# Sort of graph edges: chunk flags made two supertiles ahead by GpSimd and ScalarE, VectorE's order changed

### What does this kernel compute?

```python
x = x + _L0_gnn_ref(relu(layernorm(x)), edge_index, weight)     # segment_sum over edge[0]
x = x + _L1_gnn_ref(relu(layernorm(x)), edge_index, edge_attr_4, ...)
# _L1_gnn_ref:
    m = concatenate([h[src], h[dst], edge_attr], -1)
    m = _bn_relu(m @ Wm1 + bm1, gm1, betm1)
    msg = _bn_relu(m @ Wm2 + bm2, gm2, betm2)
    aggr = segment_sum(msg, src, num_segments=N)
    u = _bn_relu(concatenate([h, aggr], -1) @ Wu1 + bu1, gu1, betu1)
    out = _bn_relu(u @ Wu2 + bu2, gu2, betu2)
```

### What does the change do?

- The flags of supertile s+2 are made in three steps: GpSimd writes the difference chunk number minus edge's chunk into `B` (after the scatter of s-1), ScalarE squares it in place and then takes relu(1 - x). `before` (rank inside the partition) and the attributes' pieces stay on VectorE.
- VectorE's order within a supertile: the segment one-hots and the copy-out now come right after `OHL`, then `before` and attributes of s+1, then the destinations (`ANC`, `STEP`, `hit3`).
- ScalarE makes 10 of 26 segment one-hots instead of 8.
- `gpos` is double; `l_f` and the zeros of the scan lie in PSUM. TensorE's order is place(s), ranks(s+2) instead of ranks(s+1), place(s).
- Some buffers of the preparation share memory with others (left out below).

```diff
@@ -382,37 +382,48 @@
-        sel, seg_f, l_f = take(J), [take(J) for _ in range(2)], take(J)
+        sel, seg_f = take(J), [take(J) for _ in range(2)]
...
-        ACTD = 8
+        ACTD = 10
...
-        n8, gpos = take(NC), take(NC)
+        n8, gpos = take(NC), [take(NC) for _ in range(2)]
...
+        l_f = ps[:, 2560:2560 + J]
+        zps = ps[:, 2560 + J:2561 + J].to_broadcast([P, NC])
...
+        b_free = two("bfree")
+        s_z, b_sub, b_sq, e_done = sem("so_z"), sem("so_bsub"), sem("so_bsq"), sem("so_edone")
...
+                v.memset(ps[:, 2560 + J:2561 + J], 0.0)
...
@@ -554,13 +567,6 @@
                     need(count[0])
                     v.sem_inc(s_c, -count[0])
                     count[0] = 0
-
-                def flags(b, s):
-
-                    n = go(v.tensor_tensor(B3[b], iota_b[:, 0:NC].unsqueeze(1).to_broadcast([P, J, NC]),
-                                           S[:, ds(s * J, J)].unsqueeze(2).to_broadcast([P, J, NC]), ALU.is_equal))
-                    need(n)
-                    v.sem_inc(b_rdy, 1)
 
                 def before(b, s):
 
@@ -609,21 +615,17 @@
                     need(go(v.tensor_scalar(n_i, n_all, float(L - 1), None, ALU.add)))
                     need(go(v.tensor_scalar(n_i, n_i, 3, 3, ALU.logical_shift_right, ALU.logical_shift_left)))
                     need(go(v.tensor_copy(n8, n_i)))
-                    inc = go(v.tensor_tensor_scan(INC[:, 1:NC + 1], n8, zc, float(-MID), ALU.add, ALU.add))
-                    need(inc)
+                    need(go(v.tensor_tensor_scan(INC[:, 1:NC + 1], n8, zps, float(-MID), ALU.add, ALU.add)))
                     a2 = go(v.tensor_tensor(A2, INC[:, 0:NC].unsqueeze(1).to_broadcast([P, 2, NC]),
                                             RT[b][:, 0:256].rearrange("p (g c) -> p g c", g=2)[:, :, 0:NC], ALU.add))
-                    ax = go(v.tensor_tensor(ANC[:, 1:NC + 1], gpos, INC[:, 0:NC], ALU.subtract))
+                    go(v.tensor_tensor(gpos[1 - b], gpos[b], n_all, ALU.add))
                     need(a2)
                     n = go(v.tensor_tensor(prod.rearrange("p (g j c) -> p g j c", g=2, j=GJ),
                                            B[b].rearrange("p (g j c) -> p g j c", g=2, j=GJ),
                                            A2.unsqueeze(2).to_broadcast([P, 2, GJ, NC]), ALU.mult))
-                    need(ax)
-                    go(v.tensor_tensor(gpos, gpos, n_all, ALU.add))
-                    step = go(v.tensor_tensor(STEP, ANC[:, 1:NC + 2], ANC[:, 0:NC + 1], ALU.subtract))
                     need(n)
-                    n = go(v.tensor_reduce(sel, prod.rearrange("p (j c) -> p j c", c=NC), AX, ALU.add))
-                    need(n)
+                    v.sem_inc(b_free[b], 1)
+                    need(go(v.tensor_reduce(sel, prod.rearrange("p (j c) -> p j c", c=NC), AX, ALU.add)))
                     need(go(v.tensor_tensor(q_i, sel, wp[b], ALU.add)))
                     sg = go(v.tensor_scalar(sg_i, q_i, 3, None, ALU.arith_shift_right))
                     li = go(v.tensor_scalar(l_i, q_i, L - 1, None, ALU.bitwise_and))
@@ -637,27 +639,26 @@
                     need(go(v.tensor_tensor(OHL[b], iota_b[:, 0:L].unsqueeze(1).to_broadcast([P, J, L]),
                                             l_f.unsqueeze(2).to_broadcast([P, J, L]), ALU.is_equal)))
                     v.sem_inc(l_rdy, 1)
+                    for j in range(J - ACTD):
+                        n = go(v.tensor_scalar(DH[b][:, j * WS:(j + 1) * WS], iota_w, seg_f[b][:, j:j + 1], None, ALU.is_equal))
+                    if not first:
+                        take_out(1 - b)
+                    need(n)
+                    v.sem_inc(d_rdy, 1)
                     if not last:
-                        flags(1 - b, s + 1)
                         before(1 - b, s + 1)
                         attributes(1 - b)
-                    for j in range(J - ACTD):
-                        n = go(v.tensor_scalar(DH[b][:, j * WS:(j + 1) * WS], iota_w, seg_f[b][:, j:j + 1], None, ALU.is_equal))
-                    hits = go(v.tensor_tensor(hit3, INC.unsqueeze(1).to_broadcast([P, NW, NC + 1]),
-                                              g8.unsqueeze(2).to_broadcast([P, NW, NC + 1]), ALU.is_le))
-                    need(n)
-                    v.sem_inc(d_rdy, 1)
-                    need(hits)
+                    need(go(v.tensor_tensor(ANC[:, 1:NC + 1], gpos[b], INC[:, 0:NC], ALU.subtract)))
+                    go(v.tensor_tensor(STEP, ANC[:, 1:NC + 2], ANC[:, 0:NC + 1], ALU.subtract))
+                    need(go(v.tensor_tensor(hit3, INC.unsqueeze(1).to_broadcast([P, NW, NC + 1]),
+                                            g8.unsqueeze(2).to_broadcast([P, NW, NC + 1]), ALU.is_le)))
                     need(go(v.tensor_tensor(hit3, hit3, STEP.unsqueeze(1).to_broadcast([P, NW, NC + 1]), ALU.mult)))
                     need(go(v.tensor_reduce(dsum, hit3, AX, ALU.add)))
-                    if not first:
-                        take_out(1 - b)
                     go(v.tensor_tensor(dest[b], dsum, g8, ALU.add))
                     settle()
 
                 for b in range(2):
                     v.sem_inc(att_free[b], 1)
-                flags(0, 0)
                 before(0, 0)
                 attributes(0)
                 supertile(0, 0, first=True)
@@ -703,12 +704,13 @@
                                          EX[b][:, j * CH * L:(j + 1) * CH * L], start=False, stop=(j == J - 1))
                     m.then_inc(y_rdy, 1)
 
+                t.wait_ge(s_v, 14)
                 ranks(0)
+                ranks(1)
                 with t.Fori(0, NS // 2 - 1) as i:
                     for b in range(2):
-                        ranks(1 - b)
                         place(b)
-                ranks(1)
+                        ranks(b)
                 place(0)
                 place(1)
 
@@ -735,9 +737,20 @@
                         last = a.activation(DH[b][:, j * WS:(j + 1) * WS], apart[b][n], ACT.Relu, scale=-1.0, bias=1.0)
                     last.then_inc(da_rdy, 1)
                     a.sem_inc(s_sq, -ACTD)
-                with a.Fori(0, NS // 2) as i:
+                def flags(b):
+
+                    consume(a, b_sub)
+                    a.activation(B[b], B[b], ACT.Square).then_inc(b_sq, 1)
+                    consume(a, b_sq)
+                    a.activation(B[b], B[b], ACT.Relu, scale=-1.0, bias=1.0).then_inc(b_rdy, 1)
+                flags(0)
+                flags(1)
+                with a.Fori(0, NS // 2 - 1) as i:
                     for b in range(2):
                         segments(b)
+                        flags(b)
+                for b in range(2):
+                    segments(b)
 
             @block.gpsimd
             def _(gp):
@@ -776,13 +789,28 @@
                     for w in range(NW):
                         gp.indirect_dma_start(rec_d, bass.IndirectOffsetOnAxis(ix[b][:, w:w + 1], 0),
                                               stage[b][:, w * L * REC:(w + 1) * L * REC], None).then_inc(scat, 16)
+                def distances(b, s, first=False):
+
+                    if not first:
+                        consume(gp, b_free[b])
+                    gp.tensor_tensor(B3[b], iota_b[:, 0:NC].unsqueeze(1).to_broadcast([P, J, NC]),
+                                     S[:, ds(s * J, J)].unsqueeze(2).to_broadcast([P, J, NC]), ALU.subtract).then_inc(b_sub, 1)
+                gp.wait_ge(s_v, 4)
+                distances(0, 0, first=True)
+                distances(1, 1, first=True)
                 spread(0, 0)
+                distances(0, 2)
                 spread(1, 1)
                 scatter(0, 0)
-                with gp.Fori(1, NS // 2) as i:
+                distances(1, 3)
+                with gp.Fori(1, NS // 2 - 1) as i:
                     for b in range(2):
                         spread(b, i * 2 + b)
                         scatter(1 - b, i * 2 + (b - 1))
+                        distances(b, i * 2 + (b + 2))
+                for s in range(NS - 2, NS):
+                    spread(s % 2, s)
+                    scatter(1 - s % 2, s - 1)
                 scatter(1, NS - 1)
                 gp.wait_ge(scat, 16 * NW * NS)
```

More of the change, by code:

```diff
@@ L401, in build, with take_early @@
         g8, dsum, dest = take(NW), take(NW), [take(NW) for _ in range(2)]
-        zeros = take(J * 4)
+        late = HA[:, 3 * COLS + 2 * JNC:NC * (D + AGW)]
+        zeros = late[:, P:P + J * 4]
         CD = 58
[L404 to L410, removed]
+        idc_i = late[:, P + J * 4:P + J * 4 + TCOL].bitcast(I32)
+        early = [J * WS // 2]
+        def take_early(words, dt=F32):
+            a = big[:, early[0]:early[0] + words]
+            early[0] += words
+            assert early[0] <= J * WS
+            return a if dt == F32 else a.bitcast(dt)
+        over, nthr = take_early(NC), take_early(NC)
+        cnt, tiles, incl, zc = [take_early(NC) for _ in range(4)]
+        tot_i = take_early(NC, I32)
```

(11 more changed lines are left out.)

### What did one profiled run look like?

How to read it: one execution, slowest core, us unless ns; L and a number is a source line. 1 busy time by engine, 2 the same in 40 slices (tenths; PEclk the granted TensorE clock), 3 DMA queues, 4 the chain that set the end, 5 groups by cost and what they waited for, 6 DMA issues and landing times. The chain is left out here.

```text
span 17890.2 us, 194496 instructions
## 1 busy us (share of the span) xinstructions
PE 6508.5 (36%) x49674; PEld 5182.2 (29%) x49675; DVE 9497.1 (53%) x19011; ACT 3316.4 (19%) x6450; POOL 9660.2 (54%) x9968
## 2 busy tenths in 40 slices
PE   0244444442111111111116932222233332248996
PEld 0244444441000000000006831111111111124995
DVE  4899999994333333332327853333333333346775
ACT  1333333331000000000006820000000000025333
POOL 0244444445666666566665736666666666631773
PEclk6666666665555555555558965556666666669998
DMA  2000000002333333333354412222222222266331
GB/s 54 4 6 7 6 6 7 6 7 52 75 75 67 74 78 77 69 74 72 72 66 117 150 53 66 66 66 66 66 67 68 67 68 66 66 114 202 107 106 56
DMA packets 1142327, 1160.53 MB, mean 65 GB/s; under 512 B 688769, under 2 KB 832769, under 8 KB 1142018
## 3 DMA queue, kind: packets, MB, share of 16 engines
q1 hardware_dynamic: 845634, 680.39, 13.6%
q0 software_dynamic: 235008, 248.13, 9.1%
q10 hardware_dynamic: 61632, 231.44, 3.3%
HBM read 872.56 MB, written 286.75 MB: 65 GB/s over the span
## 5 line engine op out<-in xcount | busy, mean ns | idle before, releaser
L1511 POOL DMA_INDIRECT big<-b_d,big x3424 | 3285.4, 960 | 2234.4 <-POOLq L143 1196.6
L1036 POOL DMA_INDIRECT big<-h_d,big x3424 | 3285.0, 959 | 1919.2 <-issue 1120.5
L1097 DVE TENSOR_REDUCE ps<-ps 128x260 f32<-128x780 f32 x856 | 837.8, 979 | 3217.3 <-remote 1487.0
L1078 PE MATMUL ps<-big 128*128 x3424 | 741.3, 373 | 4528.0 <-issue 3254.5
L1638 DVE TENSOR_REDUCE ps<-ps 128x256 f32<-128x768 f32 x856 | 827.6, 967 | 2537.2 <-DVEq L143 1342.4
L1078 PEld LDWEIGHTS ps<-big 128*128 128x128 bf16 x3424 | 441.8, 162 | 4827.3 <-issue 4825.2
L1590 PE MATMUL ps<-big 128*128 x3424 | 608.3, 335 | 2560.8 <-issue 1978.1
L1837 POOL TENSOR_SCALAR big<-iota_f,big 128x128 f32<-128x128 f32 x1498 | 879.4, 607 | 850.0 <-DMA big<-rec_d 541.2
L777 POOL DMA_INDIRECT rec_d<-big x496 | 482.9, 974 | 1513.0 <-POOLq L143 1343.4
L1590 PEld LDWEIGHTS ps<-big 128*128 128x128 bf16 x3424 | 443.1, 160 | 2919.3 <-issue 2919.2
L1572 PE MATMUL ps<-big 128*128 128x512 f32 x856 | 770.6, 1055 | 1156.0 <-PEq L143 950.5
(11 more groups left out here) (399 smaller groups left out, 15561.9 us busy)
## 6 DMA issues: line engine op xcount, KB each, us to landing
big<-e_d SPq DMA_DIRECT2D x428, 512.0 KB, 3.2
rows_d<-big ACTq DMA_DIRECT2D x214, 544.0 KB
big<-rows_d SPq DMA_DIRECT2D x214, 544.0 KB, 3.4
HA<-slots_d SPq DMA_DIRECT2D x214, 512.0 KB
big<-slots_d SPq DMA_DIRECT2D x214, 512.0 KB
e_d<-big ACTq DMA_DIRECT2D x214, 512.0 KB
big<-rec_d SPq DMA_DIRECT2D x860, 64.0 KB, 3.0
big<-h_d,big POOLq DMA_INDIRECT x3424
```

What stands on the lines that cost most here:

```text
L1036: gp.indirect_dma_start(G[g][:, t * ROW:(t + 1) * ROW], None, h0_d, bass.IndirectOffsetOnAxis(idx[g % 2][:, t:t + 1], 0)).then_inc(gath[g] ...
L1078: m = t.matmul(XS[q % 2][:, n, 0:3 * D + 3], OT3[g % 2][:, o, :], T0[:, ds(chunks[o // 2] * TW, 3 * D + 3)], start=True, stop=True)
L1097: v.tensor_reduce(xrow[:, q * QT:(q + 1) * QT, :], XS[q % 2][:, :, 0:3 * D + 3].rearrange("p t (q w) -> p t w q", q=3), AX, ALU.add).then_ ...
L1511: gp.indirect_dma_start(G[g][:, t * D:(t + 1) * D], None, b_d, bass.IndirectOffsetOnAxis(idx[g % 2][:, t:t + 1], 0)).then_inc(gath[g], 16)
```

### How fast was the old version?

| | |
|---|---|
| median of 3 runs | 17887.9 us (17883.95 to 17906.92) |
| the profiled execution's own time, span | 17891.88 us, 17890.2 us |
| mean granted TensorE clock, share of full | 0.643 |
| whole span, busy | PE 6508.5 us, DVE 9497.1, ACT 3316.4, POOL 9660.2 |
| 1000 to 3900 us (inside the sort), busy | PE 1336.86 us, DVE 2653.07, ACT 927.90, POOL 1236.17 |
| the same stretch, granted clock | 0.68 |

### What was expected?

The prediction took VectorE in the sort to bound the kernel: -3.6 + 0.4 + 0.8 = -2.4 us per supertile, times 124 about -300 us, giving 17590 us, range 17440 to 17790.

### What happened to the run time?

The edit cost 0.9% of the run time.

The changed kernel takes 18059.84 us (median of 7 runs, 18034.3 to 18076.38) against 17894.55 us for the kernel before (median of 8 runs). The ratio of the fast runs is 1.009, 95% interval [1.0079, 1.0102]; it leaves out one slow run of the kernel before, which took 19055.83 us where the other seven took 17883.95 to 17913.21 us. The changed kernel is slower by about 165 us, and 300 us faster had been forecast.

What follows compares the result with a forecast made beforehand.

Steps and rivals of the forecast that it cites:

- VectorE binds in the sort: Sort, 124 supertiles of about 28.8 us: VectorE binds, busy 2653 of 2900 us; its per-supertile change times 124 gives the total.
- The flags leave VectorE: VectorE per supertile: 2.84 us of flags, about 0.2 us of waiting and two one-hots (0.54 us) removed, 3.6 us in all.
- Two instructions of VectorE were waiting for GpSimd's products: Two 338-element VectorE operations: about 5.0 of 5.7 us is waiting; afterwards sixteen one-hots are held about 5.4 us, +0.4.
- The subtraction takes 4.4 us: GpSimd, behind each supertile's scatter: subtraction over 2574 elements estimated at 4.4 us, from the products' 1.72 ns per element.
- Its collisions cost 0.8 us per supertile: Near the seam between supertiles: VectorE mostly reads PSUM there, so GpSimd's subtraction was charged only 0.8 us for collisions.
- the forecast's own sum of -2.4 us per supertile: VectorE's net per supertile in the sort: -3.6 + 0.4 + 0.8 = -2.4 us, about -300 us over 124.
- The strongest way to end slower: Sort: subtraction holds VectorE for its whole 4.4 us, period 30.0 us, about 18035 us; chance of any slower ending 0.08.
- ScalarE's added load, and TensorE with it, does not bind: Sort: ScalarE rises from 9 to about 17 us per period, TensorE keeps 13.4; neither binds, flags arrive in time.

### Why was the prediction wrong?

The main cause of the loss: GpSimd's new subtraction (4.49 us) runs just when VectorE does an addition of four numbers, and that addition, which needs 0.16 us, takes 4.74 us, since it waits for the subtraction to end. Both read only SBUF. This happens in nearly every supertile: the mean over 96 is 4.60 us, which is 4.44 us of waiting, or about 550 us for 124 supertiles. With nothing changed but the moment of the subtraction, moved beside the product that reads one operand from PSUM, the kernel took 0.9797 (0.9781 to 0.9814) of the time of the kernel before, instead of 1.009 (1.0079 to 1.0102), and the mean period fell from 30.08 to 25.62 us, about the 4.44 us of waiting.

The steps of the prediction:

- **VectorE binds in the sort, and the change of its period per supertile, times 124 supertiles, gives the change in time: right.** The mean period went from 28.55 to 30.08 us; 1.53 times 124 is 190 us, and the sort ended 180 us later (the first big cast behind it starts at 4386.63 instead of 4206.25 us).
- **The flags leave VectorE (2.84 us), and two one-hots with them (0.54 us): right.** The compare is absent after, and the one-hots still stand 0.27 us apart where nothing holds them (twelve in a row took 3.23 us).
- **Two instructions of VectorE were waiting for GpSimd's products, about 5.0 us, and after the change the one-hots wait instead, 0.4 us more: right.** The two short operations fell from 5.73 to 0.85 us, so 4.88 us had been waiting (5.0 had been read from the rows). The 16 one-hots took 9.42 us where 16 times 0.27 is 4.3, so 5.1 us are waiting now (5.4 had been forecast); the wait moved and did not shrink. One one-hot took 1332 ns, another 4482, the others about 341. The Trainium skill, "SBUF — State Buffer", section "Who interferes with whom", says that VectorE and GpSimd share one pair of SBUF ports, that a VectorE instruction in a two-port mode contends with GpSimd for it, and that whoever comes second blocks for the whole of the other's instruction. The trace agrees on the length of the block, with 4482 ns on one one-hot beside a GpSimd product of 4.44 us; in which mode the one-hot ran it does not show. On who is blocked the recorded starts do not always agree: the addition of four numbers was recorded as starting 0.23 us ahead of the subtraction and was the one that waited. Whether the recorded start is the moment at which the ports are taken, no run here shows.
- **The subtraction takes 4.4 us, by a rate read from GpSimd's products: right,** it took 4.50 us (mean of 96).
- **Its collisions cost 0.8 us per supertile, since most of what VectorE does at the seam reads PSUM: wrong, and this step alone turned the sign.** It cost 4.44 us, and with 4.4 in the place of 0.8 the forecast's own sum of -2.4 us per supertile becomes +1.2. The charge averaged over the mix of VectorE's work as if a long instruction on GpSimd took a share of it. But it needs only one instruction on VectorE that works purely from SBUF and is no reduce, however short, and the rest of VectorE's list stands behind it. The subtraction starts at a fixed moment, right behind the fourth indirect DMA, and the addition was starting then (2522.68 against 2522.91 us in one period). It was no accident of that one instruction either: with the addition's second operand in PSUM, it passed in 0.16 us and the shift of 99 integers behind it took 4.08 us instead of 0.21; the time was 1.0036 of before, against 1.009. The same section of the Trainium skill says that a VectorE instruction with two SBUF inputs contends with a GpSimd instruction that reads SBUF, that `tensor_scalar` can contend too, and that `tensor_reduce` on this chip never does. The runs agree: the addition and the shift were held, and a reduce of 2574 elements kept its 2.83 us beside the subtraction, as did the product with an operand in PSUM (2.84 us).
- **The strongest way to end slower, that the subtraction holds VectorE for all of its 4.4 us (30.0 us a period, 18035 us): this is what happened.** All ways to end slower together had been given a chance of 0.08. It should have been the base case, for in the kernel before an operation of 338 elements already took 4.41 us beside a GpSimd product, and 0.34 us in the changed kernel, where no product runs beside it.
- **ScalarE's added load, and TensorE with it, does not bind: right.** ScalarE was busy 1555 of 2900 us, TensorE 1259. With the subtraction moved it was 1758 of 2900 us and the period still fell to 25.6 us.

With the terms as measured (flags, two one-hots, the old wait of the two short operations, the new wait of the one-hots, the wait for the subtraction) the sum is -2.84 - 0.54 - 4.88 + 5.13 + 4.44 = +1.31 us, against 1.53 in the mean period. One cast of 104 elements grew by 0.25 us, about what is missing; its rows before and after (1000 to 3900 us, the last numbers are busy us, mean ns and idle us before):

```profile
L582 DVE CAST big<-big 128x104 bf16<-128x104 f32 x101 | 20.6, 204 | 0.0
L588 DVE CAST big<-big 128x104 bf16<-128x104 f32 x96 | 43.2, 450 | 0.0
```

After, it stands beside GpSimd's first indirect DMA, and in the period shown it ended as that issue did (2518.98 and 2518.96 us); in the kernel before, GpSimd's product had ended 0.65 us ahead of it. That the issue held it is argued and not tested, and the small gaps between instructions were not added up.

With the flags back on VectorE in the new order, the kernel took 0.997 of the time before (period 28.21 us), so neither the order nor ScalarE's larger share made it slower. The idea of the change was sound: the moment of the subtraction decided between a loss of 0.9% and a gain of 2.0%.

What stays open: why the second half of the subtraction, when it was cut in two, did not let VectorE in first (the addition took 4.88 us, to the end of both), while in the changed kernel one one-hot got in between GpSimd's two products (the one of 1332 ns ended just after the first product, and the next one waited for the second). Whether the 5.1 us in which the one-hots wait can be avoided was not tried.

### What carries over to other kernels?

Before work is given to GpSimd, ask which VectorE instructions stand in the time of each new GpSimd instruction; if a single one of them reads and writes only SBUF and is no reduce, charge the full length of the GpSimd instruction and not a share. What worked here was to let VectorE itself release the long GpSimd instruction, just as it starts work that reads PSUM or reduces (5.7 us of product and reduce covered 4.5 us of subtraction). An instruction of a few elements that takes microseconds in a timeline is a sign of such a hold: look at what ended at the same moment on the other engine.

### What was not expected of the hardware?

- Cutting GpSimd's work into two back-to-back instructions opened no gap for VectorE: the addition took 4.88 us over two halves of 2.35 us, against 4.74 us over one piece of 4.49 us.
- The hold reaches a 4-element addition that the trace has starting 0.23 us ahead of the subtraction (2522.68 and 2522.91 us); by the recorded starts it was first, and it still waited.
- It also works the other way: GpSimd's issue of an indirect DMA took 3.00 us instead of about 1 us beside VectorE's compare of two SBUF operands (2.84 us), in the kernel with the flags back on VectorE.
